# Involution stage: edge copies on VectorE, half of the patches on GpSimd, two rows of transposes among the taps

## The chip, the cores and the metric

The kernel runs on one core of a Trainium2 chip. The metric is device time in microseconds (us) of one execution. The engines are TensorE (PE: matmuls and transposes), VectorE (DVE), ScalarE (ACT), GpSimd (POOL) and SyncE (SP, which here only issues DMAs). Each engine works through its own queue in order; between engines the kernel orders work by semaphores that it writes out by hand.

## The reference, cut to what matters

Two layers, each added to its input. Layer 0 makes per-pixel 3x3 filters by a matmul and applies them; it is not touched. Layer 1 is an involution: a matmul gives, for each group of 16 channels and each pixel, a 7x7 kernel, and it is applied to the normalised input of that group.

```
r  = relu(batchnorm(einsum('bchw,oc->bohw', gn(x), w1) + b1))
wm = (einsum('bchw,oc->bohw', r, w2) + b2).reshape(b, 16, 1, 49, h, w)
xu = unfold(gn(x), 7).reshape(b, 16, 16, 49, h, w)
x  = x + (wm * xu + eps).sum(axis=3)
```

## The kernel before, in words

Only `layer1_involution` (lines 918 to 1392) changes. The output is made in 32 units: four pairs of images (`t`) times eight pairs of channel groups (`p`). A unit takes two images, each cut into two halves of 33 rows, so that 128 partitions hold four quarters of 32 channels. Blocks of 3x8 pixels are the tile of work: a block needs a patch of 9x14 = 126 input pixels, and there are 11 rows of blocks (HB) with 8 blocks across in each quarter.

A unit has two parts.

**Taps (line 1377).** For each of the 24 positions in a block (POS), PE makes three matmuls (`taps`, line 1354) into one of four PSUM banks (`aps`, APS = 4). DVE (line 1287) and then ACT (line 1195) each copy out the weights of one group, scaled and with bias, into `cols2`. A bank is free again when ACT has read it.

**Rows (lines 1379 to 1387).** The patches of the input lie in `xnq`, eight long strips per partition. For a row c, PE transposes eight patches in two halves of four (`transposes`, line 1342) into one of two PSUM banks (`tps`), ACT copies each half to the ring `xt` (line 1209, `t_copied`), and PE multiplies them with `cols2` in 64 small matmuls (`products`, line 1367) into one of two banks of `cps`. DVE adds the two groups to `res` (`add_products`, lines 1274 and 1277); products of row c wait until the sums of row c-2 are done. Before a row can be transposed, its first seven columns are overwritten for the second group with a copy of the pixels behind the patch (`wrap`, line 1180, 64 partitions x 56 elements, on ACT), since that group's patches are stored seven columns further along. The wrap of row c has to wait until row c-1 is transposed. The ring has RING_T = 6 rows, so five rows are transposed ahead of the first product, and row c+5 follows the products of row c.

Beside it the next unit is prepared. SP loads its input `xq` and layer 0's result `yq` in two halves (`load_x`, `load_y`, lines 1043 and 1051). GpSimd scales and adds them (`add_y`, lines 1128 and 1133, two instructions for each half) and then starts the sum `res` (`begin`, line 1144) when the store of that half of the unit before has landed. The normalised patches are written to `xnq` by ACT for the first group (line 1171) and by DVE for the second (line 1256), four pieces for each half: 66, 252, 330 and 1260 elements per partition for half 0, and 352, 1344, 110 and 420 for half 1. Half 0 may be overwritten when seven rows of the running unit are transposed (T_FREE), half 1 when all eleven are. After position 16 of the taps DVE sets the scales of the next unit (`norm`, NEXT_NORM). At the end of a unit's rows SP stores `res` (`store`, line 1075), half 0 after row 4 and half 1 after row 10, and only then, in its queue, loads for the unit after next.

Of the kernel before, what the change touches and what calls it, by code (L numbers as in the profile page):

```python
# [6 lines left out]
ALU = mybir.AluOpType  # L7
ACT = mybir.ActivationFunctionType
# [19 lines left out]
K1 = 7  # L28
# [889 lines left out]
def layer1_involution(nc, a, y_dram, r_dram, w2_dram, rows_dram, out, ab, yn):  # L918
# [8 lines left out]
    with ExitStack() as ctx:  # L927
# [5 lines left out]

        RING_T = 6
        cols2 = sb("cols2", [PATCH, 2, BLK // 2, 2, BR, BC, 2])
# [13 lines left out]
        gsel = sb("gsel", [P, 2])  # L949
        ident = sb("ident", [P, P])  # L950
        r_raw = r_lo[:, :, :, :].bitcast(F32)

# [20 lines left out]
        a_ready, a_dve, a_act = sem("a_ready"), sem("a_dve"), sem("a_act")  # L973
        norm_here, xn_act, xn_dve, res_begun = sem("norm_here"), sem("xn_act"), sem("xn_dve"), sem("res_begun")
        wrapped, y_scaled = sem("wrapped"), sem("y_scaled")
# [3 lines left out]

        NEXT_NORM = 16  # L980
        AHEAD = 3

# [42 lines left out]
        with nc.Block() as block:  # L1025

            @block.sync
            def _(sp):
# [6 lines left out]
                def load_x(t, p, h):  # L1035
                    u = t * PAIRS + p

                    positive(sp, xn_act, 2 * (u - 1) + (h + 1))
                    positive(sp, xn_dve, 2 * (u - 1) + (h + 1))
# [70 lines left out]
                load_r(0, 0)  # L1110
                sp.wait_ge(pads, 2)
                for h in range(2):
# [9 lines left out]
            def _(pool):  # L1122
# [11 lines left out]

                def begin(t, p):

                    u = t * PAIRS + p
                    pool.wait_ge(norm_here, u + 1)
                    for h in range(2):
                        pool.wait_ge(x1_half, 2 * u + (h + 1))  # L1140

                        positive(pool, stored[h], u * (16 * QUARTERS))
                        r0, r1 = ((0, BR * C_SPLIT), (BR * C_SPLIT, HROWS))[h]
                        pool.tensor_tensor(res[:, r0:r1, :], xq[:, HALO + r0:HALO + r1, :],  # L1144
                                           ynu[:, 1:2].rearrange("p (a b) -> p a b", a=1).to_broadcast([P, r1 - r0, W]),
                                           ALU.add).then_inc(res_begun, 1)
# [4 lines left out]
                pool.wait_ge(pads, 3)  # L1151
                for h in range(2):
                    add_y(0, h)
                begin(0, 0)
                with pool.Fori(1, UNITS) as u:
                    for h in range(2):
                        add_y(u, h)
                    begin(0, u)

            @block.scalar  # L1160
            def _(act):
# [12 lines left out]

                def wrap(u, c):

                    if c == 0 or BR * (c - 1) + PR <= SPLIT < BR * c + PR:
                        act.wait_ge(xn_dve, 2 * u + (1 if c == 0 else 2))
                    at = PC * BR * c
                    act.activation(xnq[64:P, :, at:at + K1], xnq[64:P, :, at + PATCH:at + PATCH + K1],  # L1180
                                   ACT.Identity).then_inc(wrapped, 1)

                def split(t, k):

                    act.wait_ge(r_in[k // PP], t * 32 + 32)
                    act.activation(r_hi[:, k, :, :], r_raw[:, k, :, :], ACT.Identity).then_inc(r_hi_done, 1)  # L1186

                def unit(t, p, after):
                    u = t * PAIRS + p
                    act.wait_ge(b2_in, u * 48 + 48)  # L1190
                    positive(act, c_ready, u * HB)
                    for k in range(POS):

                        act.wait_ge(a_dve, u * POS + (k + 1))
                        act.activation(cols2[:, :, :, 1, k // BC, k % BC, :], blocks_of(k % APS), ACT.Identity,  # L1195
                                       bias=b2u[:, 1, k:k + 1], scale=own[:, 1, POS - 1 - k:POS - k]).then_inc(a_act, 1)
                        if isinstance(u, int) and u == 0 and k + AHEAD < POS:
                            split(0, k + AHEAD)
                    wrap(u, 0)
                    for n in range(TG):  # L1200
                        c, half = n // 2, n % 2

                        act.wait_ge(t_ready, u * TG + (n + 1))
                        if half == 1 and c + 1 < HB:
                            wrap(u, c + 1)
                        if c >= RING_T:

                            act.wait_ge(c_ready, u * HB + (c - RING_T + 1))
                        act.activation(xt[:, c % RING_T, 4 * half:4 * half + 4, :].rearrange("p n c -> p (n c)"),  # L1209
                                       tps[0:PATCH, n % 2, :], ACT.Identity).then_inc(t_copied, 1)  # L1210
                        if after and T_FREE[0] <= n + 1 < T_FREE[0] + 4:
                            normalise(u + 1, 0, n + 1 - T_FREE[0])
                        if new_images(after):
                            split(after[0], n)
                    if after:
                        for piece in range(4):
                            normalise(u + 1, 1, piece)
                    if new_images(after):
                        for k in range(TG, POS):
# [4 lines left out]
                act.wait_ge(pads, 3)  # L1224
                for h in range(2):
# [7 lines left out]
            def _(dve):  # L1233
                def norm(t, p):
# [3 lines left out]
                    positive(dve, xn_act, 2 * u)  # L1238
                    positive(dve, xn_dve, 2 * u)
                    dve.tensor_tensor(abu[:, :, :], ab[:, t, p, :].rearrange("p (o n) -> p o n", o=1).to_broadcast([P, 3, 2]),  # L1240
# [5 lines left out]

                def normalise(u, h, piece):

                    if piece == 0:
                        dve.wait_ge(norm_here, u + 1)  # L1250
                        dve.wait_ge(x1_half, 2 * u + (h + 1))

                        positive(dve, t_ready, (u - 1) * TG + T_FREE[h])
                    pieces = patch_pieces(1, h)
                    n, to, of = pieces[piece]
                    last = dve.tensor_scalar(to, of, abu[64:P, n, 0:1], abu[64:P, n, 1:2], ALU.mult, ALU.add)  # L1256
                    if piece == len(pieces) - 1:
                        last.then_inc(xn_dve, 1)

# [20 lines left out]
                def unit(t, p, after):  # L1280
# [3 lines left out]
                    for k in range(POS):  # L1284
# [5 lines left out]
                        if k == NEXT_NORM and after:  # L1290
                            norm(*after)
                        if isinstance(u, int) and u == 0 and k + AHEAD < POS:
                            split(0, k + AHEAD)
                    k = 0
                    for c in range(HB):
                        add_products(u, c)
                        if after and c in (2, 3):
                            for piece in (2 * c - 4, 2 * c - 3):
                                normalise(u + 1, 0, piece)
                        if after and c in (7, 8):  # L1300
                            for piece in (2 * c - 14, 2 * c - 13):
                                normalise(u + 1, 1, piece)
                        if new_images(after):
# [6 lines left out]
                dve.wait_ge(const_in, 64)  # L1310
                dve.wait_ge(pads, 3)
                dve.memset(msk[:, :, :], 1.0).then_inc(masked, 1)
# [6 lines left out]
                norm(0, 0)  # L1319
                for h in range(2):  # L1320
                    for piece in range(4):
                        normalise(0, h, piece)
                for k in range(AHEAD):
# [4 lines left out]
            def _(pe):  # L1328
                def transposes(u, c):

                    if c == 0 or BR * (c - 1) + PR <= SPLIT < BR * c + PR:

                        pe.wait_ge(xn_act, 2 * u + (1 if c == 0 else 2))
                        pe.wait_ge(xn_dve, 2 * u + (1 if c == 0 else 2))

# [111 lines left out]
```

## Time and profile before

| | us |
|---|---|
| median of 3 runs | 3694.06 |
| lowest and highest | 3688.86, 3695.45 |
| profiled execution, its own time | 3687.92 |
| its span, first to last instruction | 3685.8 |
| of it the involution, from its first transposes at 2202 us | 1484 |

Busy over the whole span: PE 3146.2 us (85%), DVE 2443.9 (66%), ACT 1651.0 (45%), POOL 1549.7 (42%). These are means over layer 0, the features of layer 1 and the involution, which have different limits. A unit of the involution shows its limits in the timeline and in the chain that ended last: the timeline lists instructions with start, duration and, in brackets, how long the engine sat idle before and which engine and line ended that wait. Rows with "x17" are seventeen instructions of one line back to back, and the second number is then the time of all of them.

### The profile page before, as it was taken

How to read it: one execution, taken by the hardware profiler on the slowest of the kernel's cores; microseconds unless marked ns; L12 is line 12 of the kernel's file. 1: busy time of each engine (PE TensorE's matmuls, PEld its weight loads, DVE VectorE, ACT ScalarE, POOL GpSimd, SP SyncE). 2: the span in 40 equal slices, each digit the busy share in tenths (PEclk: the TensorE clock that was granted, in tenths of full speed). 3: DMA queues.
4: the chain of work that ended last, by engine and by line, in shares of the span. 5: the costliest groups of instructions: out<-in, count | busy, mean ns of one | idle time of the engine just before them, and what ended most of it. 6: DMA issues, size and time to landing. Idle time of an engine off the chain costs nothing. (4 is left out here: it accounts for less than half of the span.)

```text
span 3685.8 us, 94081 instructions
## 1 busy us (share of the span) xinstructions
PE 3146.2 (85%) x35984; PEld 2551.0 (69%) x35984; DVE 2443.9 (66%) x4178; ACT 1651.0 (45%) x2901; POOL 1549.7 (42%) x730
## 2 busy tenths in 40 slices
PE   5999999999999999999757637886778788877877
PEld 4888888888888888888634426665666566656666
DVE  5777777777777777776577445666555556655665
ACT  2121121212112121121156447777777777777776
POOL 3656656566565656656500033332233223322331
PEclk9999999999999999999967759998999899999999
DMA  5011020200202012000198532224232323332222
GB/s 132 21 40 44 21 64 21 64 21 18 66 21 67 18 31 56 19 21 19 53 367 345 209 102 78 77 77 123 68 87 79 106 65 81 83 110 78 77 77 56
DMA packets 132093, 290.90 MB, mean 79 GB/s; under 512 B 28369, under 2 KB 64466, under 8 KB 130770
## 3 DMA queue, kind: packets, MB, share of 16 engines
q1 hardware_dynamic: 112338, 237.76, 22.5%
q10 hardware_dynamic: 18432, 33.56, 2.4%
q0 software_dynamic: 1152, 17.30, 1.1%
q8 instruction: 106, 1.74, 0.2%
q14 instruction: 65, 0.53, 0.0%
HBM read 202.82 MB, written 85.74 MB: 78 GB/s over the span
## 5 line engine op out<-in xcount | busy, mean ns | idle before, releaser
L469 DVE SCALAR_TENSOR_TENSOR prod<-filt,bf,xn 128x512 f32<-128x512 f32 x1024 | 760.5, 748 | 408.2 <-PE filt L531 403.4
L531 PE MATMUL filt<-x_hi,wf_hi 128*128 128x512 f32 x2304 | 903.4, 392 | 4.2 <-POOL x_lo L227 4.2
L531 PE MATMUL filt<-x_hi,wf_lo 128*128 128x512 f32 x2304 | 906.7, 394 | 0.0
L531 PE MATMUL filt<-x_lo,wf_hi 128*128 128x512 f32 x2304 | 900.1, 391 | 0.0
L293 ACT ACTIVATE fu_hi<-fused 128x512 fp32r<-128x512 f32 x128 | 81.0, 632 | 1210.1 <-DVE fused L409 1210.1
L1342 PE MATMUL tps<-ident,xnq 128*126 128x128 f32 x2816 | 437.9, 299 | 189.3 <-ACT xnq L1180 188.9
L1354 PE MATMUL aps<-r_hi,w2u 128*126 128x352 f32 x1536 | 451.4, 365 | 108.8 <-DVE r_lo L1263 63.9
L1195 ACT ACTIVATE cols<-aps,b2u,own 126x352 f32<-126x352 f32 x768 | 434.3, 663 | 219.6 <-DVE cols L1287 218.1
L1274 DVE SCALAR_TENSOR_TENSOR res<-cps,gsel,res 128x192 f32<-128x192 f32 x352 | 146.3, 416 | 564.8 <-PE cps L1367 557.0
L1342 PEld LDWEIGHTS tps<-ident,xnq 128*126 128x126 f32 x2816 | 326.4, 150 | 274.9 <-issue 146.1
L245 POOL TENSOR_TENSOR sums<-prod 128x1024 f32<-128x1024 f32 x128 | 308.1, 2407 | 468.9 <-DVE prod L469 468.9
L531 PEld LDWEIGHTS filt<-x_lo,wf_hi 128*128 128x128 f32 x2304 | 433.3, 188 | 98.4
L531 PEld LDWEIGHTS filt<-x_hi,wf_hi 128*128 128x128 f32 x2304 | 433.5, 188 | 95.9 <-issue 4.4
L531 PEld LDWEIGHTS filt<-x_hi,wf_lo 128*128 128x128 f32 x2304 | 433.4, 188 | 93.2
L1144 POOL TENSOR_TENSOR res<-xq,ynu 128x960 f32<-128x960 f32 x64 | 125.3, 1958 | 827.2 <-DMA out<-res 827.2
L1209 ACT ACTIVATE xt<-tps 126x512 f32<-126x512 f32 x704 | 416.8, 596 | 124.7 <-PE tps L1342 115.6
L1287 DVE TENSOR_SCALAR cols<-aps,own,b2u 126x352 f32<-126x352 f32 x768 | 432.5, 637 | 20.7 <-PE aps L1354 19.1
L1354 PEld LDWEIGHTS aps<-r_hi,w2u 128*126 128x126 f32 x1536 | 291.0, 191 | 193.6 <-issue 70.7
L242 POOL TENSOR_TENSOR sums<-prod 128x1024 f32<-128x1024 f32 x128 | 308.8, 2413 | 226.1 <-DVE prod L469 226.1
L1367 PE MATMUL cps<-cols,xt 126*32 126x48 f32 x22528 | 323.6, 210 | 81.3 <-DVE res L1277 65.5
L1367 PEld LDWEIGHTS cps<-cols,xt 126*32 126x32 f32 x22528 | 283.2, 110 | 128.5 <-issue 128.5
L248 POOL TENSOR_TENSOR sums<-sums 128x1024 f32<-128x1024 f32 x128 | 308.3, 2409 | 10.1
(137 smaller groups left out, 3619.3 us busy)
## 6 DMA issues: line engine op xcount, KB each, us to landing
xn<-x SPq DMA_DIRECT2D x32, 1024.0 KB, 12.2
y<-ybuf ACTq DMA_DIRECT2D x128, 256.0 KB, 2.0
ys<-y SPq DMA_DIRECT2D x32, 1024.0 KB, 9.6
xs<-x SPq DMA_DIRECT2D x32, 1024.0 KB, 15.8
r<-rb POOLq DMA_DIRECT2D x8, 2112.0 KB, 11.5
r_lo<-r SPq DMA_DIRECT2D x64, 264.0 KB, 5.0
out<-res SPq DMA_DIRECT2D x128, 120.0 KB
xq<-x SPq DMA_DIRECT2D x64, 168.0 KB, 3.1
```

The costliest lines, as they stand in the source:

```text
L242: pool.tensor_tensor(sums[:, t, 0:2, :], prod[:, t, 0:2, :], prod[:, t, 2:4, :], ALU.add).then_inc(pair_sums, 1)
L245: pool.tensor_tensor(sums[:, t, 2:4, :], prod[:, t, 4:6, :], prod[:, t, 6:8, :], ALU.add).then_inc(pair_sums, 1)
L248: pool.tensor_tensor(sums[:, t, 0:2, :], sums[:, t, 0:2, :], sums[:, t, 2:4, :], ALU.add).then_inc(pool_sums, 1)
L469: dve.scalar_tensor_tensor(prod[:, t, k, :].rearrange("p (h w) -> p h w", w=W), filt[:, (t * K0 + k) % RING, :].rearrange("p (h w) -> p h ...
L531: last = pe.matmul(dst, w(t), v(t), start=(n == 0), stop=(n == len(terms) - 1))
L1195: act.activation(cols2[:, :, :, 1, k // BC, k % BC, :], blocks_of(k % APS), ACT.Identity, bias=b2u[:, 1, k:k + 1], scale=own[:, 1, POS - 1 ...
L1209: act.activation(xt[:, c % RING_T, 4 * half:4 * half + 4, :].rearrange("p n c -> p (n c)"), tps[0:PATCH, n % 2, :], ACT.Identity).then_inc ...
L1274: dve.scalar_tensor_tensor(dst, src[:, 1], gsel[:, 1:2], dst, op0=ALU.mult, op1=ALU.add).then_inc(c_first, 1)
L1287: dve.tensor_scalar(cols2[:, :, :, 0, k // BC, k % BC, :], blocks_of(k % APS), own[:, 0, POS - 1 - k:POS - k], b2u[:, 0, k:k + 1], ALU.mul ...
L1342: last = pe.transpose(tps[0:PATCH, n % 2, P * m:P * m + P], xnq[:, 4 * half + m, PC * BR * c:PC * BR * c + PATCH], ident[:, :])
L1354: last = pe.matmul(aps[0:PATCH, k % APS, 0:2 * BLK], w2u[:, part, at:at + PATCH], r[:, k, :, :].rearrange("p s n -> p (s n)"), start=(n == ...
L1367: last = pe.matmul(rows_of(c % 2)[PCH * q:PCH * q + PCH, :, :, BC * m:BC * m + BC], xt[:, c % RING_T, m, PCH * q:PCH * q + PCH], cols2[:, ...
```

## The change

- The wraps move from ACT to DVE: row 0 after position 14 and row 1 after position 21 of the taps (WRAP_AT), rows 2 and 3 after the taps, row c+4 after the sums of row c.
- The patches of the second group move from DVE to GpSimd (`normalise` in the GpSimd block), in the order patches of half 0, `begin` of half 0, patches of half 1, `begin` of half 1. A one-element multiply (`gate`) stands ahead of each half.
- The ring has four rows instead of six. Rows 0 and 1 are transposed after positions 18 and 21 of the taps (T_AT), row 2 after the taps, row c+3 after the products of row c.
- ACT copies both halves of row 0 after its own position 20 (COPY_AT) and the rest after the taps. Its patches of half 0 follow the copies 14, 15, 17 and 19 (PATCH_AT).

```diff
-        RING_T = 6
+        RING_T = 4
+        T_AT = (18, 21)
+        WRAP_AT = (14, 21)
+        COPY_AT = 20
+        PATCH_AT = (14, 15, 17, 19)
 # GpSimd
-                def begin(t, p):
...
+                def normalise(u, h):
+                    pool.wait_ge(norm_here, u + 1)
+                    pool.wait_ge(x1_half, 2 * u + 2)
+                    positive(pool, t_ready, (u - 1) * TG + T_FREE[h])
+                    pool.tensor_tensor(gate[64:P, :], gate[64:P, :], gate[64:P, :], ALU.mult)
+                    for n, to, of in patch_pieces(1, h):
+                        last = pool.tensor_scalar(to, of, abu[64:P, n, 0:1], abu[64:P, n, 1:2], ALU.mult, ALU.add)
+                    last.then_inc(xn_pool, 1)
+                def begin(u, h):
+                    pool.wait_ge(xn_pool, 2 * u + (h + 1))
+                    positive(pool, stored[h], u * (16 * QUARTERS))
...
                     for h in range(2):
                         add_y(u, h)
-                    begin(0, u)
+                    for h in range(2):
+                        normalise(u, h)
+                        begin(u, h)
 # ACT
+                        if k == COPY_AT:
+                            copy(u, 0)
+                            copy(u, 1)
-                    wrap(u, 0)
-                    for n in range(TG):
...
-                        if half == 1 and c + 1 < HB:
-                            wrap(u, c + 1)
+                    for n in range(2, TG):
+                        copy(u, n)
+                        if after and n in PATCH_AT:
+                            normalise(u + 1, 0, PATCH_AT.index(n))
 # DVE
+                def wrap(u, c):
+                    if c > 0:
+                        dve.wait_ge(t_ready, u * TG + 2 * c)
+                    if c == 0 or BR * (c - 1) + PR <= SPLIT < BR * c + PR:
+                        dve.wait_ge(xn_pool, 2 * u + (1 if c == 0 else 2))
+                    at = PC * BR * c
+                    dve.tensor_copy(xnq[64:P, :, at:at + K1], xnq[64:P, :, at + PATCH:at + PATCH + K1]).then_inc(wrapped, 1)
+                        if k in WRAP_AT:
+                            wrap(u, WRAP_AT.index(k))
+                    for c in range(len(WRAP_AT), RING_T):
+                        wrap(u, c)
                     for c in range(HB):
                         add_products(u, c)
-                        if after and c in (2, 3):
-                            for piece in (2 * c - 4, 2 * c - 3):
-                                normalise(u + 1, 0, piece)
-                        if after and c in (7, 8):
...
+                        if c + RING_T < HB:
+                            wrap(u, c + RING_T)
 # PE
                         taps(u, k)
-                    for c in range(RING_T - 1):
+                        if k in T_AT:
+                            transposes(u, T_AT.index(k))
+                    for c in range(len(T_AT), RING_T - 1):
                         transposes(u, c)
```

## Rows read from the trace of the kernel before

**Rows 1.** Groups by line, 2050 to 3686 us: count | busy, mean ns | idle before, releasers.

```profile
L1342 PE MATMUL tps<-ident,xnq 128*126 128x128 f32 x2816 | 437.9, 299 | 189.3 <-ACT xnq L1180 188.9
...
L1209 ACT ACTIVATE xt<-tps 126x512 f32<-126x512 f32 x704 | 416.8, 596 | 124.7 <-PE tps L1342 115.6
...
L1180 ACT ACTIVATE xnq<-xnq 64x56 f32<-64x56 f32 x352 | 89.2, 253 | 13.9 <-PE tps L1342 5.0 <-issue 0.3
```

**Rows 2.** Timeline of one unit: start us, us, engine, line [idle before].

```profile
2702.55 0.42 PE L1354 MATMUL aps<-r_hi,w2u 128*126 128x352 f32 x1 [0.43 <-issue]
...
2703.12 0.42 DVE L1277 SCALAR_TENSOR_TENSOR res<-cps,gsel,res 128x192 f32<-128x192 f32 x1
...
2703.82 9.48 DVE L1287 TENSOR_SCALAR cols<-aps,own,b2u 126x352 f32<-126x352 f32 x17 [0.28 <-PE aps L1354]
...
2713.38 3.96 DVE L1287 TENSOR_SCALAR cols<-aps,own,b2u 126x352 f32<-126x352 f32 x7
...
2718.43 1.09 PE L1342 MATMUL tps<-ident,xnq 128*126 128x128 f32 x8 [1.78 <-ACT xnq L1180]
...
2726.33 0.93 PE L1367 MATMUL cps<-cols,xt 126*32 126x48 f32 x64
...
2728.22 0.95 PE L1367 MATMUL cps<-cols,xt 126*32 126x48 f32 x64
```

**Rows 3.** The same timeline, second half of the rows and the next unit's start.

```profile
2735.83 0.42 DVE L1277 SCALAR_TENSOR_TENSOR res<-cps,gsel,res 128x192 f32<-128x192 f32 x1
...
2736.64 1.20 PE L1342 MATMUL tps<-ident,xnq 128*126 128x128 f32 x8 [1.34 <-ACT xnq L1180]
...
2745.17 0.93 PE L1367 MATMUL cps<-cols,xt 126*32 126x48 f32 x64 [1.75 <-DVE res L1277]
...
2746.56 0.42 PE L1354 MATMUL aps<-r_hi,w2u 128*126 128x352 f32 x1 [0.46 <-issue]
```

**Rows 4.** Layer 0: timeline of POOL, then of DVE, while both run.

```profile
457.07 2.40 POOL L245 TENSOR_TENSOR sums<-prod 128x1024 f32<-128x1024 f32 x1 [3.70 <-DVE prod L469]
459.55 2.41 POOL L248 TENSOR_TENSOR sums<-sums 128x1024 f32<-128x1024 f32 x1
...
457.66 0.15 DVE L390 RECIPROCAL rstd<-rstd 128x2 f32<-128x2 f32 x1
457.84 1.65 DVE L82 TENSOR_TENSOR nt<-rstd 128x2 f32<-128x2 f32 x1
...
459.73 2.26 DVE L84 TENSOR_SCALAR nt<-nt 128x2 f32<-128x2 f32 x1
```

**Rows 5.** DVE groups by shape, one at 2135 to 2148, two at 2200 to 3686.

```profile
L1256 DVE TENSOR_SCALAR xnq<-xq,abu 64x1260 f32<-64x1260 f32 x1 | 3.7, 3655 | 0.0
...
L1256 DVE TENSOR_SCALAR xnq<-xq,abu 64x1260 f32<-64x1260 f32 x31 | 29.3, 946 | 0.0
L1256 DVE TENSOR_SCALAR xnq<-xq,abu 64x352 f32<-64x352 f32 x31 | 25.0, 806 | 1.0
```

**Rows 6.** POOL's timeline in the unit of rows 2 and 3.

```profile
2715.34 2.11 POOL L1128 TENSOR_TENSOR yq<-yq,ynu 128x1152 f32<-128x1152 f32 x1 [4.83 <-DMA yq<-y]
2717.53 2.62 POOL L1133 TENSOR_TENSOR xq<-xq,yq 128x1152 f32<-128x1152 f32 x1
2721.42 2.43 POOL L1128 TENSOR_TENSOR yq<-yq,ynu 128x1344 f32<-128x1344 f32 x1 [1.26 <-DMA yq<-y]
2723.92 3.04 POOL L1133 TENSOR_TENSOR xq<-xq,yq 128x1344 f32<-128x1344 f32 x1
2741.24 1.79 POOL L1144 TENSOR_TENSOR res<-xq,ynu 128x960 f32<-128x960 f32 x1 [14.28 <-DMA out<-res]
```

**Rows 7.** POOL groups by shape, whole span.

```profile
L1133 POOL TENSOR_TENSOR xq<-xq,yq 128x1344 f32<-128x1344 f32 x32 | 97.4, 3042 | 2.5
...
L1149 POOL MEMSET yq<- 128x2496 f32 x1 | 2.2, 2188 | 0.0
...
L711 POOL COPY w_mix<-w_raw 128x56 f32<-128x56 f32 x1 | 0.2, 235 | 26.8 <-DMA w_raw<-w_pad 26.8
```

More of the change, by code:

```diff
@@ L950, in layer1_involution @@
         ident = sb("ident", [P, P])
+        gate = sb("gate", [P, 1])
         r_raw = r_lo[:, :, :, :].bitcast(F32)
@@ L1110, in _ @@
                 load_r(0, 0)
-                sp.wait_ge(pads, 2)
+                sp.wait_ge(pads, 4)
                 for h in range(2):
@@ L1133, in add_y @@
                     pool.tensor_tensor(xq[:, r0:r1, :], xq[:, r0:r1, :], yq[:, r0:r1, :], ALU.add).then_inc(x1_half, 1)
-                def begin(t, p):
-                    u = t * PAIRS + p
+                def normalise(u, h):
                     pool.wait_ge(norm_here, u + 1)
[L1139 to L1146, printed above, removed]
+                    pool.wait_ge(x1_half, 2 * u + 2)
[7 more added lines that the diff above has]
+                    positive(pool, stored[h], u * (16 * QUARTERS))
+                    r0, r1 = ((0, BR * C_SPLIT), (BR * C_SPLIT, HROWS))[h]
+                    pool.tensor_tensor(res[:, r0:r1, :], xq[:, HALO + r0:HALO + r1, :],
+                                       ynu[:, 1:2].rearrange("p (a b) -> p a b", a=1).to_broadcast([P, r1 - r0, W]),
+                                       ALU.add).then_inc(res_begun, 1)
+                    pool.wait_ge(res_begun, 2 * u + (h + 1))
+                pool.memset(gate[:, :], 0.0).then_inc(pads, 1)
                 pool.memset(xq[:, :, :], 0.0).then_inc(pads, 1)
@@ L1150, in _ @@
                 pool.memset(xnq[:, :, :], 0.0).then_inc(pads, 1)
-                pool.wait_ge(pads, 3)
+                pool.wait_ge(pads, 4)
                 for h in range(2):
                     add_y(0, h)
-                begin(0, 0)
+                for h in range(2):
+                    normalise(0, h)
+                    begin(0, h)
                 with pool.Fori(1, UNITS) as u:
@@ L1157, in _ @@
                         add_y(u, h)
-                    begin(0, u)
+                    for h in range(2):
+                        normalise(u, h)
+                        begin(u, h)
             @block.scalar
@@ L1173, in normalise @@
                         last.then_inc(xn_act, 1)
[L1175 to L1181, printed above, removed]
                 def split(t, k):
@@ L1186, in split, with copy @@
                     act.activation(r_hi[:, k, :, :], r_raw[:, k, :, :], ACT.Identity).then_inc(r_hi_done, 1)
+                def copy(u, n):
+                    c, half = n // 2, n % 2
+                    act.wait_ge(t_ready, u * TG + (n + 1))
+                    if c >= RING_T:
+                        act.wait_ge(c_ready, u * HB + (c - RING_T + 1))
+                    act.activation(xt[:, c % RING_T, 4 * half:4 * half + 4, :].rearrange("p n c -> p (n c)"),
+                                   tps[0:PATCH, n % 2, :], ACT.Identity).then_inc(t_copied, 1)
                 def unit(t, p, after):
@@ L1196, in unit @@
                                        bias=b2u[:, 1, k:k + 1], scale=own[:, 1, POS - 1 - k:POS - k]).then_inc(a_act, 1)
+                        if k == COPY_AT:
+                            copy(u, 0)
+                            copy(u, 1)
                         if isinstance(u, int) and u == 0 and k + AHEAD < POS:
                             split(0, k + AHEAD)
-                    wrap(u, 0)
-                    for n in range(TG):
-                        c, half = n // 2, n % 2
-                        act.wait_ge(t_ready, u * TG + (n + 1))
-                        if half == 1 and c + 1 < HB:
-                            wrap(u, c + 1)
[L1206 to L1212, printed above, removed]
+                    for n in range(2, TG):
+                        copy(u, n)
+                        if after and n in PATCH_AT:
+                            normalise(u + 1, 0, PATCH_AT.index(n))
                         if new_images(after):
-                            split(after[0], n)
+                            split(after[0], n - 2)
                     if after:
@@ L1218, in unit @@
                     if new_images(after):
-                        for k in range(TG, POS):
+                        for k in range(TG - 2, POS):
                             split(after[0], k)
@@ L1223, in _ @@
                 act.wait_ge(const_in, 64)
-                act.wait_ge(pads, 3)
+                act.wait_ge(pads, 4)
                 for h in range(2):
@@ L1245, in norm @@
                     dve.tensor_copy(ynu[:, :], yn[:, p, :]).then_inc(norm_here, 1)
[L1247 to L1258, printed above, removed]
+                def wrap(u, c):
[5 more added lines that the diff above has]
+                    dve.tensor_copy(xnq[64:P, :, at:at + K1], xnq[64:P, :, at + PATCH:at + PATCH + K1]).then_inc(wrapped, 1)
                 def split(t, k):
@@ L1296, in unit @@
                         add_products(u, c)
-                        if after and c in (2, 3):
-                            for piece in (2 * c - 4, 2 * c - 3):
-                                normalise(u + 1, 0, piece)
-                        if after and c in (7, 8):
-                            for piece in (2 * c - 14, 2 * c - 13):
-                                normalise(u + 1, 1, piece)
+                        if c + RING_T < HB:
+                            wrap(u, c + RING_T)
                         if new_images(after):
@@ L1310, in _ @@
                 dve.wait_ge(const_in, 64)
-                dve.wait_ge(pads, 3)
+                dve.wait_ge(pads, 4)
                 dve.memset(msk[:, :, :], 1.0).then_inc(masked, 1)
@@ L1319, in _ @@
                 norm(0, 0)
-                for h in range(2):
-                    for piece in range(4):
-                        normalise(0, h, piece)
                 for k in range(AHEAD):
```

8 lines of the change are left out of this document (4 added, 4 removed).

## The prediction, made before the changed kernel was run

> **What bounds the kernel now.** The groups by line come first: in the involution PE's transposes wait 189 us for ACT's wraps, which last 253 ns each [rows 1]. Next the timeline of one unit, read on a clock of its own that starts at its first tap, 2702.55 [rows 2]. DVE empties the tap banks from 1.3 at 0.56 us apiece (9.48 for 17), ACT a step behind; PE then waits for a wrap, the first transposes start at 15.9, and five rows of ping-pong between PE and ACT (wrap, transposes, two copies: about 1.7 a row) pass before the products of row 0 (I call them P0) at 23.8 and P1 at 25.7. From there a row costs PE 1.9 (P0 to P1) while nothing interferes. It does interfere later: transposes wait 1.34 for a wrap that stands behind ACT's patches, and the last products wait 1.75 for DVE, which had patches before its sums [rows 3]. The last products start at 42.6 and the next unit at 44.0. There are 31 such steps from unit to unit, so 1 us in a unit is 31 us in the kernel. PE, ACT and DVE take turns; GpSimd has long idle times [rows 6].
>
> **What decides the change: GpSimd and DVE.** The third view was layer 0's timeline of both engines [rows 4]. A DVE op on 128x2 elements, started while GpSimd's L245 ran, took 1.65 and ended at 459.49, when GpSimd ended (459.47). The next, a tensor-scalar, took 2.26 and ended at 461.99, with L248's end at 461.96. A reciprocal on 128x2 under the same L245 took 0.15. So some DVE ops that read and write only SBUF are held until the GpSimd instruction in flight ends. The involution shows it too: the 1260-element patch takes 946 ns, but 3655 at the stage's start, where GpSimd runs without a pause; the 352-element one takes 806, more than its size asks for, as GpSimd's `begin` is then running [rows 5, 6]. Evictions of PSUM are not held: seven go at 0.56 apiece while GpSimd works at 2715.3 [rows 2, 6].
>
> The wraps become DVE copies within SBUF, and no row shows a copy beside GpSimd. I take it that they are held, as the patch pieces are, which also go from SBUF to SBUF with one tensor input. The Trainium skill, "VectorE: DVE Perf Modes", section "Mode 2×_2P", puts fp32 tensor_copy and tensor_scalar in one two-port mode, and its "GPSIMD Engine Reference", section 1, says that GpSimd contends with DVE in such a mode. By that rule the held tensor-scalars are expected and the copies are held as well; no row here shows the copies.
>
> **The change part by part, on the unit's clock.**
>
> *GpSimd's times.* Half 1 of the store goes out with the last sums. Before these end at 1.0 and `add_y` starts 11.8 later [rows 2, 6]. Now DVE has no patches ahead of its last sums; they start 1.0 after the start of the last products, take two times 0.45, and end near 0.5. With the same DMAs GpSimd then multiplies at 12.3 to 14.4, adds at 14.5 to 17.1, multiplies at 18.4 to 20.8 and adds at 20.9 to 23.9 [rows 6], or 24.0 with a wrap let in between.
>
> *Taps.* The wrap after position 14 costs DVE about 0.25 (ACT's took 253 ns [rows 1]) with GpSimd idle, so position 18 is emptied at 11.6. The eight transposes after it take PE 1.0 that it has not to spare, as a bank is filled only just before DVE wants it: position 19 at 13.1, 21 at 14.2. The wrap of row 1 then comes at 14.8, 0.3 after GpSimd's add began, and is held to 17.3. Row 1's transposes follow (ACT's two copies of row 0, 596 ns each [rows 1], are long done), then positions 22 and 23 at 19.1 and 19.7. The wrap of row 2 comes at 20.2 and is held to 21.0. ACT ends its evictions at 21.0 and needs the two copies of row 1, to 22.0, before PE can finish row 2: P0 at 22.6, row 2 ready at 22.7. Now the wrap of row 3 meets GpSimd's last add and is held until 24.0. Its transposes, behind P0, start at 24.25 instead of 23.45; P1 at 25.3.
>
> That point moves little. If the wrap of row 1 slips through, the one of row 2 comes at 18.4, meets the multiply that starts at 18.4, passes at 21.0, and the wrap of row 3 is again held to 24.0. So two rows of transposes out of the way bring 0.4 before P1 (25.7 to 25.3): GpSimd's add has taken the place of the ping-pong.
>
> *Rows.* With the wraps off ACT its patches fit beside two copies a row, and PE goes at 1.9: P8 at 25.3 + 7 x 1.895 = 38.5. P9 follows by 0.85; P10 waits for the sums of row 8, 2.0 after P8's start; from P10 to the next tap it is 1.4 as before [rows 3]. The unit ends at 38.5 + 3.4 = 41.9 against 44.0, a gain of 2.1 less what GpSimd's patches hold up.
>
> *GpSimd's patches.* They start when row 6 is transposed, 31.1. Their price is not in the trace. Below it lies the memset, 0.88 ns per element; above it the two-input add, 2.26, and a 56-element copy at 235 ns, 4.2 all in [rows 7]. One tensor is read, so I take 1.0 and 0.15 an instruction, nearest to the memset. After the gate and the wrap of row 7 the pieces end at 31.7, 32.1, 32.6 and 34.0. The wrap of row 8 is due at 33.0, when row 7 is transposed, and is held to 34.0; PE wanted it done by 33.7: 0.55 lost. The wrap of row 10 comes at 37.3, ahead of `begin` of half 0 (row 4's sums at 32.8 plus the 5.0 from such sums to `begin` before [rows 3, 6], 37.8). Patches of half 1 and `begin` fall where DVE has no wrap due, and half 0 is ready 27 us before the next unit asks for it. The Trainium skill, "GPSIMD Engine Reference", section 4.1, calls one-input work on GpSimd roughly line rate; by that the pieces would be near the memset's price and the loss 0.3, a gain of 1.8 a unit.
>
> *Sum.* 2.1 - 0.55 = 1.55 a unit, 31 x 1.55 = 48, and 2 for the start, where DVE's held patches (3655 ns for one) leave the path, and the last unit, which has no GpSimd work beside it: 50. The three units that also load new images I take like the others. The profiled execution took 3687.9, 6 less than the median; on the median 3694 - 50 = 3644. For prices of 0.8 to 1.3 ns the loss is 0 to 1.05, the gain 1.0 to 2.1 a unit, the time 3628 to 3660.
>
> **The rivals.** *The wraps are not held* (copies pass beside GpSimd, or fall between its instructions). For it: no row shows a held copy, and the wraps of rows 1 and 2 come within 0.4 of an instruction's start. Against: the tensor-scalars. Then P0 comes at 20.75, P8 at 35.9, the unit ends at 39.3: 4.7 x 31 + 2 = 148, time 3546.
>
> *A second hold.* At 1.3 to 2.5 ns an element the wrap of row 8 or 9 loses more, or the same 1.05, and row 10's comes after 37.8, under `begin` of half 0, held to 39.65: 2.4 lost in all, whatever the first part was. Unit 44.3; 31 x 0.3 - 2 = +7: 3701. For it: the add's 2.26 ns.
>
> *Slower for good.* GpSimd's patches at 3 ns or more. From there the 1260-element piece delays `begin` itself, and row 10 waits for both. At 3.5 the piece ends at 39.4, row 9's wrap is 3.8 late, the unit loses 3.95 against 2.1 gained: 31 x 1.9 - 2 = +57: 3751. For it: the copy's 4.2; against: a copy that small is mostly fixed cost.
>
> *It does nothing that shows:* the gain before P1 is nil and the later one is eaten by PE's waits elsewhere, 3694.
>
> **How the numbers follow.** Forecast 0.52, not held 0.18, second hold 0.17, slower for good 0.08, nothing 0.05. A difference of 0.2% (7 us) is about what a measurement of this kernel can tell from none. Faster 0.52 + 0.18 = 0.70; the second hold lies on the border and is split, same 0.09 + 0.05 = 0.14, slower 0.08 + 0.08 = 0.16. The range takes in the case without holds and the second hold, 3546 to 3705, and leaves out little more than the slow case.
>
> **What would show it.** Right: DVE's 64x56 copies with a mean far above 0.25 and ends that fall on GpSimd's ends; the wrap of row 3 ending with the fourth `add_y` instruction near 24; unit 42.4; no wait of PE for ACT's wraps. Wrong: copies of 0.25 beside a running GpSimd; GpSimd's 64x1260 far from 1.4 us; two holds after P4; a lower granted clock of PE in the new gap before row 1's transposes.

## The result, and the profile after

| | before | after |
|---|---|---|
| median of 4 runs in the same rounds, us | 3691.46 (3687.04 to 3695.45) | 3578.30 (3576.64 to 3583.33) |
| span of the profiled execution, us | 3685.8 | 3576.5 |

The ratio is 0.9696, 95% interval 0.9679 to 0.9713: 113 us faster, where 50 had been forecast. The direction came out, the copies are held as forecast and the time lies in the range, but the gain is more than twice the forecast.

Busy time, share of the span and instructions, from the first part of the page of the changed kernel: GpSimd has the second group's patches and ACT has lost the wraps.

```profile
PE 3116.6 (87%) x35984; PEld 2566.8 (72%) x35984; DVE 2487.3 (70%) x4274; ACT 1524.4 (43%) x2549; POOL 1766.4 (49%) x1051
```

The groups by line of the changed kernel, 2050 to 3577 us (count | busy, mean ns | idle before, releasers), which answer to [rows 1]:

```profile
L1352 PE MATMUL tps<-ident,xnq 128*126 128x128 f32 x2816 | 413.4, 293 | 180.8 <-DVE xnq L1271 99.5 <-ACT xt L1208 79.4 <-issue 0.5
L1208 ACT ACTIVATE xt<-tps 126x512 f32<-126x512 f32 x704 | 389.5, 594 | 215.4 <-PE tps L1352 214.7
...
L1271 DVE COPY xnq<-xnq 64x56 f32<-64x56 f32 x352 | 172.6, 490 | 139.0 <-PE tps L1352 122.3
```

The wraps' mean is 490 ns, while one that nothing holds takes 190 (below), and PE waits 99.5 us for them; the transposes' total idle time, 180.8, has hardly fallen from 189.3, though the stage is over 100 us shorter. The timeline of one ordinary unit of the changed kernel (start us, us, engine, line, [idle before]) answers to [rows 2, 3, 6]; its first tap is at 2711.77:

```profile
2711.77 0.42 PE L1364 MATMUL aps<-r_hi,w2u 128*126 128x352 f32 x1 [0.48 <-issue]
...
2712.55 8.39 DVE L1300 TENSOR_SCALAR cols<-aps,own,b2u 126x352 f32<-126x352 f32 x15 [0.32 <-PE aps L1364]
...
2720.97 0.19 DVE L1271 COPY xnq<-xnq 64x56 f32<-64x56 f32 x1
...
2722.28 1.04 PE L1352 MATMUL tps<-ident,xnq 128*126 128x128 f32 x8
...
2723.84 1.75 DVE L1300 TENSOR_SCALAR cols<-aps,own,b2u 126x352 f32<-126x352 f32 x3 [0.20 <-PE aps L1364]
...
2723.99 2.11 POOL L1133 TENSOR_TENSOR yq<-yq,ynu 128x1152 f32<-128x1152 f32 x1 [4.79 <-DMA yq<-y]
...
2725.62 0.53 DVE L1271 COPY xnq<-xnq 64x56 f32<-64x56 f32 x1
...
2726.18 2.65 POOL L1138 TENSOR_TENSOR xq<-xq,yq 128x1152 f32<-128x1152 f32 x1
...
2726.28 1.12 PE L1352 MATMUL tps<-ident,xnq 128*126 128x128 f32 x8 [1.51 <-ACT xt L1208]
...
2729.15 0.19 DVE L1271 COPY xnq<-xnq 64x56 f32<-64x56 f32 x1
...
2730.14 2.43 POOL L1133 TENSOR_TENSOR yq<-yq,ynu 128x1344 f32<-128x1344 f32 x1 [1.31 <-DMA yq<-y]
...
2730.34 1.14 PE L1352 MATMUL tps<-ident,xnq 128*126 128x128 f32 x8 [1.97 <-ACT xt L1208]
...
2731.41 1.51 PE L1377 MATMUL cps<-cols,xt 126*32 126x48 f32 x64
2731.52 1.10 DVE L1271 COPY xnq<-xnq 64x56 f32<-64x56 f32 x1 [2.18 <-PE tps L1352]
2732.65 3.06 POOL L1138 TENSOR_TENSOR xq<-xq,yq 128x1344 f32<-128x1344 f32 x1
2732.85 1.97 PE L1352 MATMUL tps<-ident,xnq 128*126 128x128 f32 x8
...
2734.74 0.98 PE L1377 MATMUL cps<-cols,xt 126*32 126x48 f32 x64
...
2734.94 0.82 DVE L1271 COPY xnq<-xnq 64x56 f32<-64x56 f32 x1 [1.08 <-PE tps L1352]
...
2735.89 1.09 PE L1352 MATMUL tps<-ident,xnq 128*126 128x128 f32 x8 [0.16 <-DVE xnq L1271]
...
2741.02 2.97 POOL L1149 TENSOR_SCALAR xnq<-xq,abu 64x66 f32<-64x66 f32 x4
...
2742.69 1.35 DVE L1271 COPY xnq<-xnq 64x56 f32<-64x56 f32 x1
...
2744.17 1.09 PE L1352 MATMUL tps<-ident,xnq 128*126 128x128 f32 x8 [0.65 <-DVE xnq L1271]
...
2748.95 1.66 PE L1377 MATMUL cps<-cols,xt 126*32 126x48 f32 x128
...
2752.30 0.42 PE L1364 MATMUL aps<-r_hi,w2u 128*126 128x352 f32 x1 [0.40 <-issue]
```

Read the copies (L1271) against GpSimd's rows. Row 0's, with GpSimd idle, takes 0.19, and so does row 2's, which falls into GpSimd's pause between the first addition (ends 2728.83) and the second multiply. The other four shown meet a running instruction and end within 0.1 of its end: row 1's at 2726.15 (the multiply at 2726.10), row 3's at 2732.62 (2732.57), row 4's at 2735.76 (the addition at 2735.71), row 8's at 2744.04 (the patches at 2743.99). Of all 117 copies of the stage that begin under a running instruction, 113 end within 0.1 of its end. Set against the forecast, on the unit's clock:

| | before | forecast | after |
|---|---|---|---|
| first eviction | 1.3 | 1.3 | 0.8 |
| GpSimd's first multiply, second addition | 12.8, 21.4 | 12.3, 20.9 | 12.2, 20.9 |
| row 1's wrap reaches DVE, ends | | 14.8, 17.3 | 13.85, 14.4 |
| P0 | 23.8 | 22.6 | 19.6 |
| row 3's wrap ends | | 24.0 | 20.85 |
| P1 | 25.7 | 25.3 | 23.0 |
| row 4's wrap ends | | | 24.0 |
| P8 (in the forecast with row 8's loss) | | 39.05 | 37.2 |
| next unit's first tap | 44.0 | 42.4 | 40.5 |

Not every unit goes so. Of the 31 steps from unit to unit, counted here and below from one setting of the scales (`norm`) to the next, three took 44.0, 44.7 and 46.1. Ordinary steps are all but these, the first two, the three that load new images and the three behind those. The timeline of the changed kernel in the longest of the three:

```profile
2951.95 2.61 POOL L1138 TENSOR_TENSOR xq<-xq,yq 128x1152 f32<-128x1152 f32 x1
2952.03 2.58 DVE L1271 COPY xnq<-xnq 64x56 f32<-64x56 f32 x1
...
2954.74 1.97 PE L1352 MATMUL tps<-ident,xnq 128*126 128x128 f32 x8 [3.58 <-DVE xnq L1271]
...
2958.22 3.03 POOL L1138 TENSOR_TENSOR xq<-xq,yq 128x1344 f32<-128x1344 f32 x1
...
2959.18 2.11 DVE L1271 COPY xnq<-xnq 64x56 f32<-64x56 f32 x1
...
2961.42 1.97 PE L1352 MATMUL tps<-ident,xnq 128*126 128x128 f32 x8 [2.96 <-DVE xnq L1271]
```

Here the wrap of row 1 arrives 0.08 after GpSimd's first addition has begun, and is held through the whole of it, as the forecast had it for every unit; the wrap of row 2 is then held by the second addition. In the ordinary unit above the same copy arrived 0.56 before the addition, under the multiply, and was let in between the two. In the three long units DVE's work runs about 1 us late from the start: row 0's wrap comes at 10.2 to 10.5 on the unit's clock, against 9.2.

### The profile page after: what moved, and what is told of

Its sections match the earlier page's. It is cut to its first block and busy times, and to the rows that moved or that the text cites. A ratio compares the mean times of both kernels' runs of the same rounds, so it can differ in the third digit from the quotient of the medians.

```text
span 3576.5 us, 94615 instructions
## 1 busy us (share of the span) xinstructions
PE 3116.6 (87%) x35984; PEld 2566.8 (72%) x35984; DVE 2487.3 (70%) x4274; ACT 1524.4 (43%) x2549; POOL 1766.4 (49%) x1051
## 5 line engine op out<-in xcount | busy, mean ns | idle before, releaser
L1352 PE MATMUL tps<-ident,xnq 128*126 128x128 f32 x2816 | 413.4, 293 | 180.8 <-DVE xnq L1271 99.5
L1218 ACT ACTIVATE cols<-aps,b2u,own 126x352 f32<-126x352 f32 x768 | 449.9, 663 | 164.9 <-DVE cols L1300 163.7
L1300 DVE TENSOR_SCALAR cols<-aps,own,b2u 126x352 f32<-126x352 f32 x768 | 442.2, 638 | 101.4 <-PE aps L1364 100.0
L1208 ACT ACTIVATE xt<-tps 126x512 f32<-126x512 f32 x704 | 389.5, 594 | 215.4 <-PE tps L1352 214.7
L1377 PE MATMUL cps<-cols,xt 126*32 126x48 f32 x22528 | 336.7, 213 | 22.4 <-DVE res L1290 13.5
L1377 PEld LDWEIGHTS cps<-cols,xt 126*32 126x32 f32 x22528 | 290.4, 112 | 80.1 <-issue 76.5
L1271 DVE COPY xnq<-xnq 64x56 f32<-64x56 f32 x352 | 172.6, 490 | 139.0 <-PE tps L1352 122.3
## 6 DMA issues: line engine op xcount, KB each, us to landing
xn<-x SPq DMA_DIRECT2D x32, 1024.0 KB, 12.2
```

Of the source, the lines that this page charges most:

```text
L1271: dve.tensor_copy(xnq[64:P, :, at:at + K1], xnq[64:P, :, at + PATCH:at + PATCH + K1]).then_inc(wrapped, 1)
L1300: dve.tensor_scalar(cols2[:, :, :, 0, k // BC, k % BC, :], blocks_of(k % APS), own[:, 0, POS - 1 - k:POS - k], b2u[:, 0, k:k + 1], ALU.mul ...
L1352: last = pe.transpose(tps[0:PATCH, n % 2, P * m:P * m + P], xnq[:, 4 * half + m, PC * BR * c:PC * BR * c + PATCH], ident[:, :])
L1377: last = pe.matmul(rows_of(c % 2)[PCH * q:PCH * q + PCH, :, :, BC * m:BC * m + BC], xt[:, c % RING_T, m, PCH * q:PCH * q + PCH], cols2[:, ...
```

## The experiments

Each ratio is to the kernel before, run in the same rounds on the same chip (medians 3695.0 for the first four, 3695.8 for the next four, 3695.9 for the last). The theory: copies on DVE wait for GpSimd's running instruction, and in the taps a shift of tenths decides which instruction each meets. The rivals: the positions alone set the time, or GpSimd's slower patches do. The kernel before differed by up to 4 us between the rounds (3691.5 with the changed kernel), so differences of a few us between runs of different rounds say nothing.

**The wraps as reductions.** The same elements, written by another DVE operation.

```diff
-dve.tensor_copy(xnq[64:P, :, at:at + K1], xnq[64:P, :, at + PATCH:at + PATCH + K1]).then_inc(wrapped, 1)
+dve.tensor_reduce(xnq[64:P, :, at:at + K1],
+                  xnq[64:P, :, at + PATCH:at + PATCH + K1].rearrange("p n (k o) -> p n k o", o=1),
+                  mybir.AxisListType.X, ALU.max).then_inc(wrapped, 1)
```

> The changed kernel with one instruction exchanged: DVE's wraps are made by a reduction over an axis of length one instead of a copy, 64x56 in and out as before. Theory (DVE's copies are held by GpSimd, and the holds lie on the path): if this form is not held, every wrap lasts one short time of 0.2 to 0.4 us whatever GpSimd does, PE's 0.67 us wait before row 8 and the late wraps of rows 3 and 4 go, and the two long units of the changed kernel (44.7 and 46.1 us) become like the others; a unit comes from 40.5 to about 39.4, the kernel from 3578 to about 3535. Rival A (any DVE op that reads and writes only SBUF is held): the same long wraps, 3578. Rival B (the holds are there but hidden by PE's waits for ACT's copies): short wraps, still within 8 us of 3578.

Measured: 3514.16 us, ratio 0.9505 (0.9481 to 0.9529), 64 less than the changed kernel. The lines view of this kernel, of the same stage:

```profile
L1354 PE MATMUL tps<-ident,xnq 128*126 128x128 f32 x2816 | 406.1, 289 | 128.8 <-ACT xt L1208 116.5 <-DVE xnq L1271 8.7 <-issue 1.5
...
L1271 DVE TENSOR_REDUCE xnq<-xnq 64x56 f32<-64x56 f32 x352 | 73.7, 209 | 129.5 <-PE tps L1354 109.9
```

And its timeline, one wrap under GpSimd's second addition:

```profile
2703.22 3.07 POOL L1138 TENSOR_TENSOR xq<-xq,yq 128x1344 f32<-128x1344 f32 x1
...
2704.13 0.22 DVE L1271 TENSOR_REDUCE xnq<-xnq 64x56 f32<-64x56 f32 x1 [0.19 <-PE tps L1354]
```

The reduction runs in the midst of an addition and takes what it always takes: the longest of the 352 lasts 0.22 us, the longest copy of the changed kernel 2.58. PE's wait for DVE's wraps falls from 99.5 to 8.7 us. That settles the hold; it costs the changed kernel about 64 us, where some 43 had been expected. The Trainium skill, "SBUF — State Buffer", section "Who interferes with whom", says that a copy or a tensor-scalar may take a port pair that DVE shares with GpSimd, that one of the two then blocks for the other's whole instruction, and that a tensor_reduce on trn2 never contends; the copies that end with GpSimd's instructions and the reductions that pass beside them agree with it.

**Row 1's wrap made later.** DVE empties position 21 three times, so that the wrap comes some 1.3 later.

```diff
+for n in range(2 if k == WRAP_AT[1] else 0):
+    dve.tensor_scalar(cols2[:, :, :, 0, k // BC, k % BC, :], blocks_of(k % APS),
+                      own[:, 0, POS - 1 - k:POS - k], b2u[:, 0, k:k + 1], ALU.mult,
+                      ALU.add).then_inc(again, 1)
+    dve.wait_ge(again, 2 * u + n + 1)
```

> The changed kernel with position 21 emptied by DVE three times instead of once (same data, about 1.3 us more DVE work just ahead of row 1's wrap). Theory (what made the changed kernel beat the forecast is that row 1's wrap comes 0.5 us before GpSimd's first add begins): the wrap now falls into the add and waits for its end, row 2's wrap falls into the next multiply, as in the two long units; a unit takes 44 to 46 us, the kernel 3700 to 3745. Rival (when the wrap comes does not matter): at most the added 1.3 us a unit, so at most 3620.

Measured: 3710.69, ratio 1.0044 (1.003 to 1.0059). The lines view:

```profile
L1357 PE MATMUL tps<-ident,xnq 128*126 128x128 f32 x2816 | 452.1, 312 | 253.0 <-DVE xnq L1271 245.8 <-ACT xt L1208 3.8 <-issue 1.0
```

An ordinary step now takes 44.5 to 47.2 us, and PE waits 245.8 us for the wraps. Row 1's wrap comes at 15.2 on the clock of an ordinary unit, behind the start of the first addition, and is held to its end. Some 1.3 us of work a unit cost 132 us, 4.3 a unit, and the whole gain with them.

**Both.** The added work with wraps that nothing holds, which prices that work by itself.

```diff
-dve.tensor_copy(...)
+dve.tensor_reduce(...)
+for n in range(2 if k == WRAP_AT[1] else 0):
...
```

> Both edits together: position 21 emptied three times, and the wraps made by the reduction. Theory: without holds the added DVE work costs at most itself, 0 to 1.3 us a unit over the reduction alone, 3535 to 3575. Rival (the added work disturbs something else than the holds): as slow as with the copies, 3700 or more.

Measured: 3569.40, ratio 0.9652 (0.9629 to 0.9674), 55 more than with reductions alone, 1.8 a unit, where the expectation allowed the 1.3 of the work itself. So of the 132 us some 77 come with holds that the changed kernel did not have. The rival, that the positions alone set the time, has no place for a difference of 141 us by the kind of instruction. In both numbers the lower clock behind longer waits is counted in: from 2240 to 3430 us the mean granted clock is 0.94 in the changed kernel and 0.96 with reductions, but 0.88 with the late copies and 0.92 with the late reductions.

**The wraps on ACT again**, in the changed order.

```diff
 # ACT
+if k == WRAP_AT[0]:
+    wrap(u, 0)
...
+if half == 1 and c + 1 < HB:
+    wrap(u, c + 1)
 # DVE
-if k in WRAP_AT:
-    wrap(u, WRAP_AT.index(k))
...
```

> The changed kernel with the wraps back on ACT (row 0 after position 14, row 1 between its two copies of row 0, the rest before the second copy of the row ahead, as before the change); patches on GpSimd, four-row ring and transposes among the taps stay. Theory (DVE pays for the wraps with holds, ACT pays by making PE wait behind its patches): no holds, but waits of PE for ACT's wraps and patches return, about 2 us in the rows against 1.7 us of holds saved and 0.5 us more ACT work in the taps: 41.5 to 42 us a unit, 3610 to 3625. Rival (the wraps' engine is what the change lives on): 44 us a unit, near 3690.

Measured: 3589.10, ratio 0.9714 (0.9685 to 0.9743), under both expectations. The lines view:

```profile
L1358 PE MATMUL tps<-ident,xnq 128*126 128x128 f32 x2816 | 436.9, 299 | 157.2 <-ACT xnq L1205 153.3 <-ACT xt L1218 1.2
```

Ordinary steps take 40.9 to 43.2. PE waits 153.3 us for ACT's wraps, yet the time is only 11 above the changed kernel's, and the intervals of the two ratios overlap: as copies the wraps gain nearly nothing by going to DVE, since what ACT's queue cost them GpSimd's instructions now cost.

**The second group's patches on DVE again.** After the sums and wraps of rows 4, 5 (half 0) and 9, 10 (half 1), two pieces each.

```diff
 # GpSimd
-normalise(u, h)
 # DVE
+if after and c in (4, 5):
+    for piece in (2 * c - 8, 2 * c - 7):
+        normalise(u + 1, 0, piece)
+if after and c in (9, 10):
+    for piece in (2 * c - 18, 2 * c - 17):
+        normalise(u + 1, 1, piece)
```

> The changed kernel with the second group's patches back on DVE (half 0 after the sums of rows 4 and 5, half 1 after those of rows 9 and 10), everything else as changed. Theory: row 8's wrap is no longer held by GpSimd's 1260-element piece (0.65 us a unit back), but DVE's patches stand ahead of the last sums and of the next unit's first eviction (about 1.8 and 0.9 us): 42 to 42.5 us a unit, 3620 to 3640. Rival (GpSimd's patches cost as much as they free): 40.5, within 10 us of 3578.

Measured: 3622.59, ratio 0.9803 (0.9787 to 0.982). The time is as expected, the steps are not: leaving out the first two, those with new images and those behind them, twelve of 23 take 40.8 to 41.3 us, hardly more than in the changed kernel, and eleven 42.3 to 47.0. In the longer ones a wrap comes behind the start of a GpSimd addition, as row 1's does here, and is held to its end:

```profile
2295.07 2.62 POOL L1138 TENSOR_TENSOR xq<-xq,yq 128x1152 f32<-128x1152 f32 x1
2295.34 2.40 DVE L1271 COPY xnq<-xnq 64x56 f32<-64x56 f32 x1
```

The patches on GpSimd are worth 44 us in the changed kernel, though they hold row 8's wrap, but most of the 44 lies in the long steps. In most units row 1's wrap now comes at 15.4 to 15.5 and the addition starts at 15.1 to 15.8, so a few tenths decide again.

**Nothing among the taps.** All transposes, wraps and copies after them; the ring of four, the later wraps and the patches stay.

```diff
-T_AT = (18, 21)
-WRAP_AT = (14, 21)
-COPY_AT = 20
+T_AT = ()
+WRAP_AT = ()
+COPY_AT = -1
```

> The changed kernel with no transposes, wraps or copies among the taps: rows 0 to 2 follow the taps. Theory (holds): the wraps of rows 1 to 3 then come one after the other while GpSimd is in add_y, and row 3's is held to the end of the last add, 24.0 on the unit's clock, so the products of row 1 start at 25.3 and a unit takes about 42.7: 3630 to 3650. Rival (the two rows among the taps are worth their full ping-pong, 1.4 us a row): 43.3 or more, 3665.

Measured: 3643.29, ratio 0.9847 (0.9824 to 0.9869). The time is as expected; the steps spread from 40.6 to 46.7. The lines view:

```profile
L1352 PE MATMUL tps<-ident,xnq 128*126 128x128 f32 x2816 | 452.5, 311 | 185.8 <-DVE xnq L1271 170.6 <-ACT xt L1208 12.4 <-issue 0.9
```

Having the two rows among the taps is worth 65 us, where the forecast gave them 0.4 us a unit. Part of it is holds (170.6 us of waiting for wraps against 99.5) and clock (0.89 granted from 2240 to 3430 us against 0.94; 452.5 us of transposes against 413.4). The 11, 44 and 65 us of these three runs take out one part at a time and do not add up to the gain. The ring of four rows stayed in every run, so its share is not shown.

**Earlier places, without holds.** Row 1's wrap after position 20, the copies of row 0 after 18, the wraps as reductions.

```diff
-WRAP_AT = (14, 21)
-COPY_AT = 20
+WRAP_AT = (14, 20)
+COPY_AT = 18
```

> The kernel with the reduction for the wraps, and now ACT copies row 0 after position 18 instead of 20 and DVE wraps row 1 after position 20 instead of 21. Theory (with the holds gone, PE's wait of 1.5 us for ACT's copies before row 1's transposes, and the empty stretch behind it, are what is late in the taps): 1.5 us a unit less than the reduction alone, and the low clock in the first rows, which costs 1.5 us in about half of its units, comes less often: 3440 to 3470. Rival (ACT's own evictions and copies set the end of the taps, wherever the copies stand): within 10 us of 3514.

Measured: 3477.39, ratio 0.9412 (0.9396 to 0.9427), 7 us above the range expected, and 37 below the reductions alone.

**Row 1 copied among the taps too**, on top of that.

```diff
-COPY_AT = 18
+COPY_AT = (18, 22)
...
-if k == COPY_AT:
-    copy(u, 0)
-    copy(u, 1)
+if k in COPY_AT:
+    copy(u, 2 * COPY_AT.index(k))
+    copy(u, 2 * COPY_AT.index(k) + 1)
```

> As the one with the earlier copies, and ACT copies row 1 after position 22 as well. Theory: ACT's total work is the same and the products wait for its last eviction, so only the wait of row 2's transposes for these copies goes: 0 to 0.5 us a unit, 3430 to 3470. Rival (the copies push ACT's last evictions, and with them the first products, 1.1 us back): 30 us slower than with the earlier copies alone.

Measured: 3447.42, ratio 0.9327 (0.9311 to 0.9342), in the range expected, though the 30 us gained are 1.0 a unit where 0 to 0.5 had been expected. It is the fastest version, 131 us below the changed kernel and 248 below the kernel before. Its lines view:

```profile
L1354 PE MATMUL tps<-ident,xnq 128*126 128x128 f32 x2816 | 387.9, 280 | 81.1 <-ACT xt L1208 73.5 <-DVE xnq L1271 5.1
```

Of the transposes' idle time 81.1 us are left, most of it for ACT's copies, and the ordinary step is 36.8 us, the same within 0.3 from unit to unit.

**The fastest version with copies again.** The wraps alone are turned back. (Positions 14 and 20 in the expectation are the places of the wraps; the transposes stay after 18 and 21.)

```diff
-dve.tensor_reduce(...)
+dve.tensor_copy(xnq[64:P, :, at:at + K1], xnq[64:P, :, at + PATCH:at + PATCH + K1]).then_inc(wrapped, 1)
```

> The fastest variant so far (wraps by reduction, two transposes after positions 14 and 20, copies after 18 and 22) with the wraps turned back into copies and nothing else. Theory of the hold: with GpSimd's instructions where that variant has them, wrap 2 waits for the end of the first addition, row 3's wrap for the second multiply, row 4's for the second addition and row 8's for the piece of a patch, about 3 us a unit in all, some 90 us of 31 units: about 3540 us (3500 to 3560). Rival, that the positions carry the gain and the kind of instruction little: within 20 us of 3447.

Measured: 3554.15, ratio 0.9626 (0.9595 to 0.9657), within the theory's range and 87 us outside the rival's. The kind of instruction alone makes 107 us here, and the clock hardly differs: 0.97 granted from 2240 to 3430 us, against 0.98 with reductions. Its lines view, and its timeline in a unit whose first tap is at 2692.22:

```profile
L1352 PE MATMUL tps<-ident,xnq 128*126 128x128 f32 x2816 | 392.6, 283 | 184.1 <-DVE xnq L1271 140.5 <-ACT xt L1208 42.4 <-issue 0.6
```

```profile
2713.12 3.05 POOL L1138 TENSOR_TENSOR xq<-xq,yq 128x1344 f32<-128x1344 f32 x1
...
2714.43 1.79 DVE L1271 COPY xnq<-xnq 64x56 f32<-64x56 f32 x1 [0.44 <-PE tps L1352]
2716.35 1.09 PE L1352 MATMUL tps<-ident,xnq 128*126 128x128 f32 x8 [1.19 <-DVE xnq L1271]
```

Row 4's wrap is held to the end of the second addition and its transposes start 24.1 after the unit's first tap: the same 24.1 as in the changed kernel (2735.89 less 2711.77). The step, apart from one of 46.0, is 39.4 to 40.8 in this kernel and 40.1 to 40.7 in the changed one. So with copies an ordinary unit gains nothing from the earlier places: the end of GpSimd's second addition sets it. What this kernel has less than the changed one (24 us) lies in the first units, the long steps and those with new images.

## Why the prediction was right and wrong

**Right.** The hold, which no row of before had shown for a copy; GpSimd's four instructions to 0.1; evictions that are not held; a row of 1.9 once nothing interferes; the 1260-element piece (1.41 forecast, 1437 ns measured); row 8's loss (0.55 forecast, 0.65 of PE's waiting measured), with some luck, as the pieces ended 3.2 after row 6 was transposed and not 2.9, and PE too was ready for row 8 later; `begin` of half 0 just after row 10's wrap (2747.54 and 2747.18); 3.4 from P8 to the next tap (2752.30 less 2748.95). One sum was rounded the wrong way: 25.3 + 7 x 1.895 is 38.6 and not 38.5, which takes 2 us off the forecast's gain.

**The step that failed** is in the part on the taps: "The wrap of row 1 then comes at 14.8, 0.3 after GpSimd's add began, and is held to 17.3", and with it "the wrap of row 3 meets GpSimd's last add and is held until 24.0". Two terms ahead of it were too large. The first eviction came at 0.8 and not 1.3, because DVE's last sums end earlier; the working had used that for GpSimd's start but not for DVE's own evictions. And the transposes of row 0 were put at 1.0 "that it has not to spare": while DVE did a wrap and the scales of the next unit, PE had filled banks ahead, and DVE then waited 0.20. Position 19 began at 12.1, not 13.1, and row 1's wrap came at 13.85. It passed between multiply and addition instead of 0.3 too late; P0 came at 19.6 and row 3's wrap met the multiply instead of the addition. That this arrival decides is shown by the run that makes it later: there the wrap falls into the addition, and the ordinary step is 44.5 to 47.2.

**"That point moves little"** failed with it. The last addition ends at 24.0 as forecast and one wrap does end there, but it is row 4's and not row 3's. One row is 1.9 us, and the unit is shorter than forecast by 1.9 (42.4 less 40.5). The side case had put row 2's wrap at 18.4, at the multiply's start; it came at 17.4, in the pause before it. On the path that the forecast had described, the changed kernel's three long steps took 44.0 to 46.1 and not 42.4: the forecast's gain was too good even for that path, as row 1's transposes took 1.97 there and not 1.1, and in the longest row 2's wrap came at 22.0 and not 20.2, under the second addition and not the multiply. The rival "not held" named the condition, "or fall between its instructions", which nearly held for two wraps of the ordinary unit (row 1's was let in after 0.53, row 2's fell into the pause); its time, 3546, is near neither this kernel nor the one with reductions (3514).

**Where the 104 us between the first and the last setting of the scales lie.** The sum took all 31 steps alike. Twenty ordinary ones went from 44.3 on average (the one read in [rows 2, 3] is one of the shorter) to 40.5: 76 us. The three long ones gained nothing, nor did the first two. The other 29 us lie in the three steps with new images (64.9, 64.3 and 64.2 became 54.5, 57.9 and 54.6) and those behind them. "The three units that also load new images I take like the others" is a second miss, by some 20 us; ACT there no longer has wraps beside the splitting of the new features, and DVE no patches beside it. Neither alone explains it: these steps take 55.8 to 57.1 with the wraps on ACT again and 54.5 to 56.0 with the patches on DVE again. The cause stays open.

**The clock** was named as a thing that could go wrong, in the gap before row 1's transposes. It did fall, a little later. The windows of the changed kernel (us; length; busy time and count of PE, PEld, DVE, ACT, POOL; granted clock; DMA):

```profile
2729.77:2731.77 2.00, 1.43 (x28) 1.20 (x32) 0.25 (x1) 1.74 (x5) 1.63 (x1) 0.92 0.41 94
2731.77:2733.77 2.00, 2.00 (x65) 1.88 (x54) 1.60 (x3) 0.34 (x1) 1.92 (x2) 0.50 0.01 1
2733.77:2735.77 2.00, 1.95 (x69) 1.48 (x68) 0.90 (x2) 1.20 (x2) 1.94 (x1) 0.73 0.00 0
```

After waits of 1.51 and 1.97 before the transposes of rows 1 and 2 the granted clock is 0.50, 1.2 GHz, and P0 takes 1.51 and row 3's transposes 1.97, against 0.93 [rows 2] and 1.09. In this unit the addition's end hides that, as row 4's wrap would have had to wait for it in any case; a unit at full clock, with row 4's copy held for 1.80, took the same 40.5. Where nothing is held it shows: with reductions the ordinary steps are near 38.2 or near 39.7, and in one unit of each the granted clock from 20 to 26 on its clock is 1.00 and 0.72.

## What to carry to other kernels

Where one engine's instruction can be held to the end of another engine's, a forecast needs each arrival to better than the gap between the other engine's instructions: 0.6 us in the taps decided between two paths that lie 3.5 to 5.6 us a unit apart. Give both paths a time and a chance, and count what the change takes from the front of the unit for every engine, not only for the one that the question is about. Better than placing work between such instructions is an operation that isn't held; try it first, and choose the places afterwards.

## What the runs showed that I had not expected

A reduction over an axis of one element moves the same 64x56 elements as the copy, in 209 ns against 190 unheld, and passes beside GpSimd; with it the best places tried give 36.8 us a unit, against some 40.5 with copies in the same places. GpSimd's one-input patches have a fixed cost of about 0.35 us: from 420 to 1344 elements 0.87 ns each ((1549 - 746) / 924), and 746 less 420 x 0.87 leaves 0.38. The groups by shape of the changed kernel's POOL, 2100 to 3577 us:

```profile
L1149 POOL TENSOR_SCALAR xnq<-xq,abu 64x1344 f32<-64x1344 f32 x32 | 49.6, 1549 | 0.0
L1149 POOL TENSOR_SCALAR xnq<-xq,abu 64x1260 f32<-64x1260 f32 x32 | 46.0, 1437 | 0.0
L1149 POOL TENSOR_SCALAR xnq<-xq,abu 64x420 f32<-64x420 f32 x32 | 23.9, 746 | 0.0
```

The forecast of 1.0 ns and 0.15 lay near it for the large pieces and far off for the small ones (415 ns measured for 66 elements, 216 by the forecast). They start the 1260-element piece, which holds row 8's wrap, later: 1.53 us after the first piece in the unit above (2742.55 less 2741.02), 1.10 by the forecast's prices. The Trainium skill, "GPSIMD Engine Reference", section 4.1, calls such work roughly line rate; per element the trace agrees, near the memset's 0.88 [rows 7], and the fixed cost comes on top.
